# Second attention of a two-layer graph network: the mask loads move from the sync engine's queue to GpSimd's

### What does this kernel compute?

```python
node_att = softmax(x @ node_w, axis=0)
h = x @ edge_w
e = h @ h.T                              # 4096 x 4096, symmetric
e = where(adj > 0, e, -9e15)
edge_att = softmax(e, axis=1)
output = adj * (node_att * edge_att) @ (x @ weight) + bias
x = layernorm(x + output)
```

### Which lines change?

Mask loads are begun by GpSimd. It goes through the pieces in the order in which VectorE masks them: it waits until a piece has been masked, begins the load that refills that buffer, and then converts the load begun two pieces earlier. The sync engine no longer waits for masked pieces. The loads count in four new semaphores.

```diff
-            def load_neg(n):
-                t, i = n // NC, n % NC
-                c = (t // IT + i) % NC
-                sp.dma_start(neg[:, i % 4, :], bf_r[:, t, c * IC:(c + 1) * IC]).then_inc(neg_in[i % 4], 16)
...
                 for i in range(NC + 1):
-                    for c in masked_at(t, i) if i < NC else ():
-                        j = 0 if c == LEFT else c
-                        if (c or t % IT == 0) and t * NC + j + 4 < NT * NC:
-
-                            sp.wait_ge(s["s_done"], neg_spent(t, j))
-                            load_neg(t * NC + j + 4)
                     if (t, i - 1) in TURN:
                         store_turned(t, i - 1)
...
         @block.gpsimd
         def _(pool):
+            def load_neg(t, j):
+
+                pool.wait_ge(s["s_done"], neg_spent(t, j))
+                n = t * NC + j + 4
+                c = (n // NC // IT + n % NC) % NC
+                pool.dma_start(neg[:, n % 4, :], bf_r[:, n // NC, c * IC:(c + 1) * IC]).then_inc(neg_got[n % 4], 16)
+
             def to_mask(n):
                 j, turn = n % 4, n // 4 + 1
-                pool.wait_ge(neg_in[j], turn * 16)
+                pool.wait_ge(neg_got[j], turn * 16 - 16)
...
-            for t in range(NT):
-                for i in range(NC):
-                    if t * NC + i + 4 < NT * NC:
-                        to_mask(t * NC + i + 4)
-                if t:
+            spent = [(t, 0 if c == LEFT else c) for t, c in PIECES if c or t % IT == 0]
+            spent = [(t, j) for t, j in spent if t * NC + j + 4 < NT * NC]
+            for n, (t, j) in enumerate(spent):
+                load_neg(t, j)
+                if n >= 2:
+                    to_mask(spent[n - 2][0] * NC + spent[n - 2][1] + 4)
+                if j == NC - 1 and t:
                     add_bias(t - 1)
+            for t, j in spent[-2:]:
+                to_mask(t * NC + j + 4)
+            add_bias(NT - 2)
             add_bias(NT - 1)
```

More of the change, by code:

```diff
@@ L1412, in attend1 @@
     s = {n: sem("a1_" + n) for n in names}
-    neg_in, neg_done = k.neg_in, k.neg_done
+    neg_done = k.neg_done
+    neg_got = [sem(f"a1_neg_got{i}") for i in range(4)]
     pT_in = [sem(f"a1_pT_in{i}") for i in range(4)]
```

### Where does the old version spend its time?

The page is one execution under the profiler, slowest core; times in us unless marked ns, Lnnn a source line. Parts: engine busy times, 40 slices in busy tenths (PEclk is TensorE's granted clock), DMA queues, the critical chain, the costliest instruction groups (busy, mean ns, idle before and its releaser), DMA issues. The chain is left out here.

```text
span 2478.1 us, 58233 instructions
## 1 busy us (share of the span) xinstructions
PE 2390.8 (96%) x23650; PEld 1640.9 (66%) x23650; DVE 1669.0 (67%) x4731; ACT 1486.2 (60%) x2385; POOL 249.6 (10%) x305
## 2 busy tenths in 40 slices
PE   6798999999999999999999999999999999999997
PEld 3444999999999999999744445555545444444443
DVE  6568999999999999999955233333343344455553
ACT  2368888888888888878533334344454444445442
POOL 0000000000000000000000011111112122222331
PEclk9999999999999999999999999999999999999999
DMA  8776484848484848463253265565666667788885
GB/s 225 175 248 152 126 193 134 196 136 198 136 198 135 199 134 193 134 125 113 50 135 85 68 148 135 137 145 142 157 162 159 170 174 190 193 213 213 209 203 139
DMA packets 753741, 395.02 MB, mean 159 GB/s; under 512 B 485688, under 2 KB 713536, under 8 KB 751424
## 3 DMA queue, kind: packets, MB, share of 16 engines
q1 hardware_dynamic: 749232, 382.91, 62.5%
q10 hardware_dynamic: 4240, 8.39, 1.0%
HBM read 182.46 MB, written 91.29 MB: 110 GB/s over the span
## 5 line engine op out<-in xcount | busy, mean ns | idle before, releaser
L998 PE MATMUL bank<-xs,mask 128*128 128x129 f16 x16384 | 969.1, 220 | 21.5 <-DVE mask L1107 18.8
L998 PEld LDWEIGHTS bank<-xs,mask 128*128 128x128 bf16 x16384 | 950.3, 97 | 40.6 <-DVE mask L1107 33.0
L1036 ACT ACTIVATE sign<-f2b,f 128x512 bf16<-128x512 f32 x1024 | 671.1, 714 | 154.8 <-DVE mask L1107 150.7
L1595 PE MATMUL bank<-v,pT 128*128 128x512 f16 x3072 | 692.0, 380 | 7.3 <-DMA pT<-low_row 7.0
L1107 DVE TENSOR_SCALAR mask<-sign,qm 128x512 bf16<-128x512 bf16 x2048 | 599.3, 346 | 11.3 <-PE bank L998 0.5
L1595 PEld LDWEIGHTS bank<-v,pT 128*128 128x128 f16 x3072 | 300.6, 98 | 342.9 <-DMA pT<-low_row 10.2
L1568 PE MATMUL bank<-hT 128*128 128x512 f16 (+3 forms) x1728 | 367.1, 362 | 2.3 <-PEq L1207 2.3
L1097 DVE TENSOR_TENSOR sign<-sign,aT 128x1024 bf16<-128x1024 bf16 x512 | 349.3, 682 | 6.2 <-ACT sign L1036 6.2
L1693 DVE CUSTOM_DVE_ANT_0 pr<-bank,neg 128x512 f32<-128x512 f32 (+3 forms) x144 | 93.0, 646 | 338.1 <-PE bank L1568 337.8
L1630 ACT ACTIVATE e_row<-bank 128x512 f32<-128x512 f32 (+2 forms) x136 | 75.9, 558 | 404.5 <-DVE cmax L1693 404.4
L1715 DVE TENSOR_TENSOR low_row<-pr,high_row 128x1024 f16<-128x1024 f32 x128 | 163.7, 1280 | 227.6 <-ACT high_row L1651 227.5
(11 more groups left out here) (152 smaller groups left out, 1375.4 us busy)
## 6 DMA issues: line engine op xcount, KB each, us to landing
stage<-in_adj_dram SPq DMA_DIRECT2D x128, 512.0 KB, 4.8
adj_scratch<-row_bf SPq DMA_DIRECT2D x128, 256.0 KB, 3.1
neg<-adj_scratch SPq DMA_DIRECT2D x256, 128.0 KB, 2.6
e_scratch<-e_col SPq DMA_DIRECT2D x112, 256.0 KB, 2.4
y_scratch<-x_in SPq DMA_DIRECT2D x32, 256.0 KB, 3.8
f2b<-f_scratch SPq DMA_DIRECT2D x32, 256.0 KB, 4.3
y<-y_scratch SPq DMA_DIRECT2D x8, 1024.0 KB, 5.7
x_scratch<-y SPq DMA_DIRECT2D x8, 1024.0 KB, 4.3
```

The lines of the kernel that those rows point to most:

```text
L998: op = nc.tensor.matmul(slot(h % 2, i), mask[:, t4, br, it * P:(it + 1) * P], xs[:, h, bass.ds(q * 4 + t4, 1), br, pt, 0:XW].rearrange("p ...
L1036: last = nc.scalar.activation(sign[:, q % 2 * 2 + u, j, :], f2b[:, h % 2, :], ACT.Sign, bias=k.f12[:, h, bass.ds(q * 4 + 2 * u + j, 1)])
L1595: last = nc.tensor.matmul(bank[6 + t % 2][:], pT[:, g // 2, a, g % 2 * 4 + j, :], v[:, b, g * 4 + j, :], start=(g == 0 and j == 0 and a == b),
```

### How long did it take before?

| | |
|---|---|
| time, median of 3 runs | 2483.58 us (2483.07 to 2484.41) |
| profiled execution: time, span | 2479.91 us, 2478.1 us |
| TensorE busy, whole span | 2390.8 us (96%) |
| GpSimd busy, whole span | 249.6 us (10%) |
| TensorE busy from 2200 to 2300 us | 99.99 of 100 us |
| TensorE busy from 2400 to 2478 us | 65.27 of 78 us |
| VectorE idle for GpSimd's masks, 1500 us to the end | 30.0 us, 47 times |
| mask loads on the sync queue in this stage | 236, 128 KB each, 2.6 us to landing (median) |

### What did the forecast say?

TensorE was taken to bound the stage until about 2300 us, then a loop between loads of e; 6 tiles x 4.6 us less 3, about 25 us more, gave 2508 us, between 2484 and 2548, chance 0.77 slower.

### Faster or slower?

Slower: a run takes 0.78% more time than it did.

The changed kernel takes 2503.32 us (median of 4 runs, 2501.76 to 2505.97) against 2483.99 us: 1.0078 times the time before, 95% interval 1.0061 to 1.0096. The profiled execution took 2501.76 us, with a span of 2500.0 us, 21.9 us more than before.

The account below looks back on a forecast made before the run.

Parts of the forecast that it names:

- a loop from one load of e to the next: Last tiles, about 26 to 31, TensorE idle: loads, masked pieces, low halves, transposes and store set a period of 27.9 us.
- The step per piece: Late masked pieces on GpSimd: six steps of 1.96 us after the first piece, from load issue 0.8 and conversion 1.16 us.
- the term of 4.6 us a tile: Late tiles: masked pieces end at about 2409.5 us, 4.6 us later; at the bounds about 2 or 7 us a tile.
- the earlier transposes: Sync queue freed of waits sends the second transpose pair earlier; not in the loop, since the third pair waits for VectorE.
- the order: On GpSimd, the mask of piece n+2 is converted only after piece n is masked and another load begun; adds to the loop.
- the second transpose pair: Transposes of a late tile on the sync queue: go out earlier with the change, but claimed to be outside the loop.
- the way to the other side: Late tiles: GpSimd issue nearly free, earlier transposes save 1 us each, about 2478 us; chance 0.10 of faster by over 0.2%.

### Why was the prediction right in its time, and which of its steps missed?

The change lets GpSimd begin the loads of the mask and convert each load two pieces later. The prediction was 2508 us, between 2484 and 2548, slower; measured were 2503.3 us, 1.0078 times the time before (1.0061 to 1.0096). The main cause is that begun by GpSimd the mask loads hold up the masked pieces of the last tiles, whose loop sets the time there: in tiles 27 to 31 the pieces take 10.4 us in the mean instead of 8.1, and from the load of e of tile 25 to the end the kernel takes 240.4 us instead of 224.5. With the new way in tiles 0 to 23 only, the kernel took 2485.7 us.

Four kernels make a ladder from before to after, by medians: the new order alone 2485.3 us (+2.1, not clear of zero); with GpSimd kept busy 0.52 us in place of each issue 2489.1 us (+3.9); with the loads really begun by GpSimd, and the sync engine still waiting as before, 2497.6 us (+8.4); with these waits gone too, the changed kernel, 2503.3 us (+5.8).

Their traces, one of each, divide the time from the load of e of tile 25 to that of tile 31, six tiles, into three parts (us):

| kernel | issue of the load to its first piece | the masked pieces | their end to the next load | sum |
|---|---|---|---|---|
| before | 48.8 | 47.9 | 66.0 | 162.6 |
| the new order alone | 49.4 | 48.3 | 66.3 | 164.0 |
| and GpSimd kept busy | 49.1 | 52.2 | 65.0 | 166.3 |
| loads begun by GpSimd, old waits | 51.3 | 54.4 | 66.7 | 172.5 |
| changed | 51.3 | 61.6 | 64.1 | 177.0 |

A second kernel with the changed way in these tiles (only the masks of tiles 0 and 1 loaded by the sync engine) has 51.4, 61.0, 62.0 and 174.4 us, so a difference of 2 to 3 us in a sum can be noise.

- **Where the kernel is bound.** The prediction had TensorE as the bound up to 2300 us and a loop from one load of e to the next behind it, ruling in tiles 26 to 31. This held. The load of e comes 6.0 us late in tile 25 and 20.3 us late in tile 31, and from tile 3 to tile 25 only 0.1 us is lost. TensorE feels the late pieces also ahead of its transposes of e: it waits 16.3 us there after 2250 us, against 4.9 before.
- **The step per piece.** It was 1.96 us: an estimate of 0.8 for the issue and 1.16 for the conversion, one behind the other. It measured 1.31 us at best, where before a piece took 1.20 us. The issue is 0.56 us and runs under the VectorE piece. The conversion is 0.61 us; the 1.16 us taken from the rows of before was a conversion held up by VectorE's pieces, so that time was counted twice. The Trainium skill, "SBUF — State Buffer", section "Who interferes with whom", says that a VectorE instruction with two SBUF inputs contends with a GpSimd instruction that reads SBUF, and not with one that only writes. The traces agree: next to pieces of this kind two conversions took 2.20 us together in the kernel with the new order alone, while all 52 fills of a buffer by GpSimd after 2250 us took 0.52 us. So the term of 4.6 us a tile was mis-sized: the pieces took 2.4 us more in the mean of tiles 27 to 31, and 1.25 us more with the sync engine's old waits put back, so without the earlier transposes.
- **Why masks come late.** The prediction laid it on the order, that the mask of piece n+2 is converted only after piece n, together with the time of the issue. The order was wrong as a cause by itself: with the order alone, the loads left to the sync engine, the kernel took 2485.3 us, ratio 1.0008 (0.9999 to 1.0017). And with a third mask standing ready, but the next load behind a wait for the landing of an earlier one, it took 2506.6 us. What costs is the loads themselves. Beyond GpSimd's time, for which the fills stand, their being in its queue costs 8.4 us. In tiles 26 to 31 a mask load of the sync engine, in the kernel with the fills, was begun 0.58 us after the end of the piece that freed its buffer and landed 3.05 us later, in the mean; begun by GpSimd, with the same waits on the sync engine, 1.04 and 3.80 us. By the table 6.2 us lie between tiles 25 and 31, roughly: 2.2 us in the masked pieces, 2.2 us ahead of the first piece, where the load of e lands later, and 1.7 us behind the pieces. Why these last two parts grow stays open.
- **The freed sync queue.** The prediction counted the earlier transposes as harmless, or as the way in which the time might fall by 1 us a tile. It held that the second transpose pair is not in the loop; in the kernel before, the chain of tile 30 goes through that pair's landing (3.15 us from 2403.05 us), and in the changed kernel it does not. From the end of the pieces to the next load of e that tile takes 10.8 us instead of 11.3, so what the prediction gave as the way to the other side is there, by 0.5 us. The earlier transposes cost more than that: with the old waits of the sync engine put back, the kernel took 2497.6 us, 5.8 us less. By the table the masked pieces then take 7.2 us less and the stretch behind them 2.6 us more. In tile 27 of the changed kernel the transposes at 2325.12 and 2326.46 us fall among the mask loads, of which three land 4.9 to 6.3 us after their issue, a conversion waits 1.70 us for its load and VectorE 2.46 us for the conversion; with the waits back these transposes go out behind four of the loads, and the first three land in 2.6 to 3.4 us. In the median of the late tiles the landing is no shorter with the waits back (3.3 against 3.2 us), so this is shown for tile 27, and that all of the 5.8 us comes about so is not shown. The Trainium skill, "DMA: Bandwidth & Descriptors", section "Issuing engines are not separate DMA queues", has DMAs of several engines interleave on the same 16 DMA engines; the mask loads of tile 27 that land later beside the transposes agree with that.
- **The start of the stage.** The prediction has no term for it, and up to the load of e of tile 3 the kernel loses 5.9 us. The first conversion comes after 7.3 us in which GpSimd does nothing, VectorE waits 5.8 us for it and TensorE 2.5. With the masks of tiles 0 and 1 left to the sync engine the stretch up to tile 3 was 2.7 us shorter. Of the rest, 1.0 us lies ahead of the stage and 1.7 us are TensorE's clock: 24 matmuls took 7.03 us instead of 5.34, at a mean granted clock of 0.66 from 1388 to 1392 us, between its two levels of 1.2 and 2.4 GHz, after it had stood idle 2.3 us as it does before too; 0.5 us are left over. The slower clock isn't the change's doing as far as the runs show, since the kernel with the new way in tiles 0 to 23 alone, and so the same start, had 5.34 us, and the one with the first masks loaded by the sync engine 7.03 us.

So the loop of the last tiles and the direction were right, and that the time came so close is luck: a term two to four times too large in six tiles (4.6 us against 2.4, or 1.25 without the earlier transposes) met two costs, the start and the freed transposes, that the prediction left out.

### What carries over to other kernels?

Before loads move to another engine to free a queue, look at what that queue's waits held back: here they kept transposes out of the way of small urgent loads, and taking them away cost about 5 of 20 us. A duration taken from a trace may hold a wait for a shared port; compare it with the shortest one of the same form before adding it to something else (1.16 against 0.61 us here). And a move that looks free while TensorE is full, as it was up to tile 25, is paid in the few tiles where a chain of loads and waits sets the pace.

### What did the runs show of the hardware?

- GpSimd idles 6.7 to 7.4 us before the first conversion of the stage if other instructions (three fills, or three DMA issues) are first in line, and the engine then waits for nothing that the profile shows. With a conversion first in line nothing of it is seen, as the engine was waiting at it in any case. It isn't an effect of DMAs, since a kernel with fills in place of the issues has it too (7.39 us). The Trainium skill, "GPSIMD Engine Reference", section "Instruction dispatch", puts about 6 us of loading code, unseen in the profile, on the first call of a freshly loaded kernel; the gap is of that size, but no run here shows what fills it.
- A load of 128 KB begun by GpSimd takes 0.56 us of its time, and lands 2.9 us after the issue in the median, against 2.6 us from the sync queue. The Trainium skill, "DMA: Bandwidth & Descriptors", section "Latency and other measured facts", has about 1 us to the first byte where software makes the descriptors, against about 0.6 us where hardware does. The page of the profile puts these loads on a queue of kind software_dynamic, and the 0.3 us between the two medians is near the difference of those two figures.
